# A fused eight-core audio tower: the last attention in compact form, a new order in the state-space part, and a weight product in eight parts

**Profile.** How to read it: one execution, slowest core, us unless ns; L and a number is a source line. 1 busy time by engine, 2 the same in 40 slices (tenths; PEclk the granted TensorE clock), 3 DMA queues, 4 the chain that set the end, 5 groups by cost and what they waited for, 6 DMA issues and landing times.

```text
span 368.1 us, 5704 instructions; the slowest of 8 cores (362.1 to 368.1 us)
## 1 busy us (share of the span) xinstructions
PE 299.6 (81%) x2149; PEld 210.6 (57%) x2149; DVE 221.9 (60%) x476; ACT 146.9 (40%) x412; POOL 17.6 (5%) x32
## 2 busy tenths in 40 slices
PE   0335665987796799789988789999988899989997
PEld 0000022233132236379977777688988688979997
DVE  0354879778878884346876745944886573236121
ACT  2000013321421442427464246915793445337553
POOL 2000000000000000030001000610000001000000
PEclk9965699699699899999999999999999969999999
DMA  8999999999999999975991392000168300003881
GB/s 211 314 344 313 349 345 342 338 337 323 337 335 343 340 340 332 315 272 162 313 317 44 96 284 93 0 2 2 43 193 240 100 0 2 0 2 108 276 265 47
DMA packets 16301, 77.45 MB, mean 210 GB/s; under 512 B 1809, under 2 KB 2321, under 8 KB 15378
## 3 DMA queue, kind: packets, MB, share of 16 engines
q1 hardware_dynamic: 16274, 77.09, 64.4%
HBM read 77.02 MB, written 0.07 MB: 209 GB/s over the span
## 4 chain that ended last, share of the span: by engine, by line
PE 47%; DMA 27%; DVE 14%; ACT 8%; issue 3%; POOL 0%; SPq 0%; DVEq 0%; ACTq 0%
PE banks L179 46%; DMA big<-tok_w 24%; DVE big L257 5%; DMA wslot<-ffn 3%; ACT big L1294 2%; ACT big L728 2%; DVE big L1322 1%; ACT weights L483 1%; DVE eg L1094 1%; ACT big L1302 1%; DVE stat L296 0%; POOL big L1268 0%; PE banks L326 0%; SPq L223 0%; DVE xT L309 0%
## 5 line engine op out<-in xcount | busy, mean ns | idle before, releaser
L257 DVE TENSOR_TENSOR big<-big,weights 128x1536 f32<-128x1536 f32 (+1 forms) x54 | 90.8, 1697 | 39.2 <-DMA big<-tok_w 38.5
L179 PE MATMUL banks<-big,side 128*32 128x512 f32 (+1 forms) x330 | 65.6, 688 | 47.2 <-DVE big L257 47.1
L179 PE MATMUL banks<-weights 128*128 128x128 f32 (+6 forms) x556 | 74.5, 363 | 2.7 <-ACT weights L483 2.3
L179 PEld LDWEIGHTS banks<-weights 128*128 128x128 f32 (+2 forms) x556 | 52.2, 170 | 32.2 <-issue 28.9
L179 PEld LDWEIGHTS banks<-big,side 128*32 128x32 f32 x330 | 10.8, 116 | 81.6 <-DVE big L257 66.5
L179 PE MATMUL banks<-wslot,hid 128*128 128x128 f32 x324 | 42.8, 276 | 0.9 <-DVE zN L760 0.5
L179 PE MATMUL banks<-xT,wslot 128*128 128x128 f32 x280 | 37.9, 280 | 4.2 <-DVE hid L746 2.3
L179 PEld LDWEIGHTS banks<-wslot,hid 128*128 128x128 f32 x324 | 39.3, 192 | 1.4 <-DVE hid L746 0.6
L179 PEld LDWEIGHTS banks<-xT,wslot 128*128 128x128 f32 x280 | 33.8, 192 | 6.1 <-DVE hid L746 2.8
L179 PE MATMUL banks<-big 128*128 128x128 f32 (+5 forms) x182 | 28.1, 317 | 0.8 <-DVE big L1017 0.4
L179 PEld LDWEIGHTS banks<-big 128*128 128x128 f32 (+2 forms) x182 | 22.7, 185 | 5.3 <-issue 2.8
(11 more groups left out here) (365 smaller groups left out, 332.9 us busy)
## 6 DMA issues: line engine op xcount, KB each, us to landing
big<-tok_w SPq DMA_DIRECT2D x51, 768.0 KB, 15.4
wslot<-ffn SPq DMA_DIRECT2D x36, 512.0 KB, 5.7
weights<-pack SPq DMA_DIRECT2D x3, 1193.5 KB, 22.5
wslot<-ffn SPq DMA_DIRECT2D x9, 384.0 KB, 8.8
weights<-pack SPq DMA_DIRECT2D x1, 2934.5 KB, 16.6
weights<-tok_m SPq DMA_DIRECT2D x1, 1728.0 KB, 15.9
weights<-pack SPq DMA_DIRECT2D x1, 1194.0 KB, 10.4
weights<-pack SPq DMA_DIRECT2D x1, 1116.0 KB, 11.9
```

What stands on the lines that cost most here:

```text
L179: return nc.tensor.matmul(o, l, r, start=start, stop=stop, skip_group_check=True, **kw)
L257: o.tell(V.tensor_tensor(w, w, m.unsqueeze(2).to_broadcast([128, n, ET, D]), ALU.mult), "tok_masked")
```

**Starting point.**

| what | before |
|---|---|
| time, median of 3 runs | 371.19 us (369.52 to 372.62) |
| the profiled execution's own time | 369.94 us |
| span of its slowest core (core 1) | 368.1 us |
| spans of the cores | 362.1 to 368.1 us |
| busy TensorE, VectorE, ScalarE, GpSimd | 299.6, 221.9, 146.9, 17.6 us |
| DMA traffic from 235 to 251 us, and from 290 to 328 us | 1 GB/s or less |
| granted clock, core 1 | 0.935 |

**Task.**

```python
xc = silu(conv(xi) + conv_b)                 # depthwise, 4 taps
dt, Bp, Cp = split(xc @ x_proj_w.T)
dt = softplus(dt @ dt_proj_w.T + dt_proj_b)
dA, dBx = exp(dt[..., None] * A), dt[..., None] * Bp * xc[..., None]
h = dA_t * h + dBx_t;  y_t = einsum(h, C_t)  # for each step t
y = (ys + xc * D_param) * silu(z)            # then a causal softmax attention on y
```

```python
x = x + conv(x) + conv_b                     # depthwise, 4 taps
k = ln(mlp(x)) * normk_g + normk_b;  q = ln(x @ Wq.T) * normq_g + normq_b
v_hat = v + mlp(v);  eta = softplus(mlp(x)) * 0.1;  alpha = sigmoid(mlp(x))
y_t = mem @ q_t;  kn = k_t / |k_t|;  err = mem @ kn - v_hat_t
mem = mem @ (alpha * I - eta * outer(kn, kn)) - eta * outer(err, kn)
out = y @ out_W.T + out_b
```

**Change tried.** GpSimd's product of the convolution's taps with the input weights, one instruction of 1024 columns, becomes eight of 128, each behind one expert of the layer before. In the state-space part the diagonal matrix that brings in B is made in four parts, and the step sizes are ahead of it on TensorE; the term with D is a product with a diagonal matrix in TensorE's sum; all eight quarters are summed by TensorE, GpSimd weighs five of them and VectorE three; the copies of queries and keys are on two engines, and the softmax takes a minimum of negated scores. In the last attention the convolution reads the turned norm from PSUM and has its residual in the last tap; the keys are computed ahead of eta, alpha and queries; the decays are built as a table of 128 rows by 8 heads by 16 steps and spread over the blocks by VectorE; the queries' scale and shift are put on behind their turn; and the solve has three levels, with the last factor (1+M^8) applied to the queries' products.

```diff
-            if c != 5:
+            if c not in (5, 6):
...
-            pool.wait_ge(*done("logits", 2))
-            o.tell_step(Q.tensor_tensor(wconv[:, :, :, :], W("a2_cw").rearrange("p (c d k) -> p c d k", c=2, d=4),
-                                        W("a2_in", 0, 256).rearrange("p (c k) -> p c k", c=2).unsqueeze(2).to_broadcast([128, 2, 4, 128]),
-                                        ALU.mult), "a2_wconv")
+            for x in range(8):
+                c, d = x // 4, x % 4
+                pool.wait_ge(*done("ffn_down", FIRST[1] + x + 1))
+                last = Q.tensor_tensor(wconv[:, c, d, :], W("a2_cw", x * 128, (x + 1) * 128), W("a2_in", c * 128, (c + 1) * 128),
+                                       ALU.mult)
+            o.tell_step(last, "a2_wconv")
...
+            for c in range(2):
+                mm(bank(5 + c, 0, 128), W("a2_dtb", c * 128, (c + 1) * 128), ones1[:, :], True, False)
...
             o.tell(last, "a2_c4")
-            for c in range(2):
-                last = mm(bank(5, 0, STATES), half(xcv, c), W("a2_xp", c * 40 + 8, c * 40 + 8 + STATES), c == 0, c == 1)
-            o.tell(last, "a2_bT")
-            for c in range(2):
-                mm(bank(6 + c, 0, 128), W("a2_dtb", c * 128, (c + 1) * 128), ones1[:, :], True, False)
             pe.wait_ge(*done("a2_dtl"))
             for c in range(2):
-                last = mm(bank(6 + c, 0, 128), W("a2_dtw", c * 128, (c + 1) * 128), dtl, False, True)
+                last = mm(bank(5 + c, 0, 128), W("a2_dtw", c * 128, (c + 1) * 128), dtl, False, True)
             o.tell(last, "a2_dt")
+            for c in range(2):
+                last = mm(bank(7, 0, STATES), half(xcv, c), W("a2_xp", c * 40 + 8, c * 40 + 8 + STATES), c == 0, c == 1)
+            o.tell(last, "a2_bT")
             pe.wait_ge(*done("a2_cm"))
...
             o.tell(last, "a2_cbc")
...
-            pe.wait_ge(*done("a2_hc", 1))
-            state_sum(0, 0, True, False)
+            pe.wait_ge(*done("a2_cs", 4))
             pe.wait_ge(*done("a2_hc", 2))
+            pe.wait_ge(*done("a2_diagD"))
+            mm(bank(0, 0, 128), diagD[:, 0, :], half(xcv, 0), True, False)
+            state_sum(0, 0, False, False)
             state_sum(0, 1, False, False)
             pe.wait_ge(*done("a2_hp", 1))
-            o.tell(state_sum(0, 2, False, True), "a2_ysum")
+            state_sum(0, 2, False, False)
             pe.wait_ge(*done("a2_hp", 2))
-            state_sum(1, 0, True, False)
+            o.tell(state_sum(0, 3, False, True), "a2_ysum")
+            mm(bank(1, 0, 128), diagD[:, 1, :], half(xcv, 1), True, False)
             pe.wait_ge(*done("a2_hp", 3))
+            state_sum(1, 0, False, False)
+            pe.wait_ge(*done("a2_hp", 4))
             state_sum(1, 1, False, False)
+            pe.wait_ge(*done("a2_hp", 5))
+            state_sum(1, 2, False, False)
             pe.wait_ge(*done("a2_hc", 3))
-            state_sum(1, 2, False, False)
-            pe.wait_ge(*done("a2_hc", 4))
             o.tell(state_sum(1, 3, False, True), "a2_ysum")
             pe.wait_ge(*done("a2_mcopy2"))
...
-            o.step(weigh(0, 2, 1))
-            o.step(weigh(0, 3, 2))
-            o.tell(Q.tensor_tensor(quarter(dB[0], 2), quarter(dB[0], 2), quarter(dB[0], 3), ALU.add), "a2_hp")
+            o.tell(weigh(0, 2, 1), "a2_hp")
+            o.tell(weigh(0, 3, 2), "a2_hp")
             o.tell(weigh(1, 0, 3), "a2_hp")
             o.tell(weigh(1, 1, 4), "a2_hp")
+            o.tell(weigh(1, 2, 4), "a2_hp")
 
         def a2_act(act, o):
+            for c in range(2):
+                last = A.activation(diagD[:, c, :], W("ident"), ACT.Copy, scale=W("a2_d", c, c + 1))
+            o.tell(last, "a2_diagD")
...
-            o.tell(V.tensor_tensor(diag.rearrange("p (s n) -> p s n", n=P), W("ident").unsqueeze(1).to_broadcast([128, STATES, P]),
-                                   bank(5, 0, STATES).unsqueeze(2).to_broadcast([128, STATES, P]), ALU.mult), "a2_diag")
-
+
+            def diagonal(q):
+                return V.tensor_tensor(quarter(diag, q).rearrange("p (s n) -> p s n", n=P), W("ident").unsqueeze(1).to_broadcast([128, 4, P]),
+                                       bank(7, 4 * q, 4 * q + 4).unsqueeze(2).to_broadcast([128, 4, P]), ALU.mult)
+
+            o.tell(diagonal(0), "a2_diag")
+            o.tell(diagonal(1), "a2_diag")
             dve.wait_ge(*done("a2_l"))
             o.tell_step(V.scalar_tensor_tensor(out=c2(dt), in0=dtz, scalar=0.0, in1=c2(nab), op0=ALU.max, op1=ALU.add), "a2_dt_ready")
             dve.wait_ge(*done("a2_xc", 2))
             o.tell(V.tensor_tensor(dtx, dt, xcv, ALU.mult), "a2_dtx")
+            o.tell(diagonal(2), "a2_diag2")
             for c in range(2):
                 dve.wait_ge(*done("a2_dtxT", c + 1))
                 o.tell(V.tensor_copy(half(dtxT, c), bank(4 + c, 0, 128)), "a2_turned")
+            o.tell(diagonal(3), "a2_diag3")
...
-                for q in (2 * c, 2 * c + 1):
+                for q in ((0, 1), (3,))[c]:
                     dve.wait_ge(*done("a2_scan", 4 * c + q + 1))
                     o.tell(V.tensor_tensor(quarter(dB[c], q), quarter(dA[c], q), bank(q), ALU.mult), "a2_hc")
             for c in range(2):
                 dve.wait_ge(*done("a2_ysum", c + 1))
-                o.step(V.scalar_tensor_tensor(out=half(ym, c), in0=half(xcv, c), scalar=W("a2_d", c, c + 1),
-                                              in1=bank(c, 0, 128), op0=ALU.mult, op1=ALU.add))
                 if c == 0:
                     dve.wait_ge(*done("a2_zg"))
-                o.tell(V.tensor_tensor(half(ym, c), half(ym, c), half(zg, c), ALU.mult), "a2_ym")
+                o.tell(V.tensor_tensor(half(ym, c), bank(c, 0, 128), half(zg, c), ALU.mult), "a2_ym")
+            dve.wait_ge(*done("a2_qk"))
+            o.tell(V.tensor_copy(half(qk2, 1), bank(7, 0, 128)), "a2_kcopy")
             dve.wait_ge(*done("a2_s"))
-            o.step(V.scalar_tensor_tensor(out=at2, in0=bank(6, 256, 384), scalar=128.0 ** -0.5, in1=W("causal_add"),
-                                          op0=ALU.mult, op1=ALU.add))
-            o.step(V.tensor_reduce(sm2[:, 0:1], at2, AX_X, ALU.max))
-            o.tell(V.tensor_scalar(sm2[:, 1:2], sm2[:, 0:1], -1.0, None, ALU.mult), "a2_shift")
+            o.step(V.scalar_tensor_tensor(out=at2, in0=bank(6, 256, 384), scalar=-(128.0 ** -0.5), in1=W("causal_add"),
+                                          op0=ALU.mult, op1=ALU.subtract))
+            o.tell(V.tensor_reduce(sm2[:, 1:2], at2, AX_X, ALU.min), "a2_shift")
...
-            keep_warm(10, bank(1, 0, 128))
+            keep_warm(7, bank(1, 0, 128))
...
-            o.tell(mm(bank(2), x3, W("a3_wq")), "a3_q")
+            mm(bank(2, 0, 256), x3, W("a3_wq", 0, 256))
             pe.wait_ge(*done("a3_silu"))
+            o.tell(mm(bank(3), sk, W("a3_k1")), "a3_k")
             mm(bank(7, 128, 136), se, W("a3_e1"))
             o.tell(mm(bank(7, 136, 144), sa, W("a3_a1")), "a3_ea")
-            o.tell(mm(bank(3), sk, W("a3_k1")), "a3_k")
             for f in range(4):
                 last = mm(bank(1, f * 128, (f + 1) * 128), W("a3_v1", f * 128, (f + 1) * 128), sv)
             o.tell(last, "a3_vT")
-            pe.wait_ge(*done("a3_vTcopy"))
-            for f in range(4):
-                last = mm(bank(4, 0, 128, rows=64), W("a3_h2", f * 64, (f + 1) * 64), vT3[:, f, :], f == 0, f == 3)
-            o.tell(last, "a3_h")
-            pe.wait_ge(*done("a3_la"))
-            o.tell(mm(bank(7, 256, 264), W("incl01"), la3[:, 0, :]), "a3_cum")
+            o.tell(mm(bank(2, 256, 512), x3, W("a3_wq", 256, 512)), "a3_q")
+            mm(bank(4), sv, W("a3_v1"), True, False)
             pe.wait_ge(*done("a3_kk"))
             for g in range(4):
                 last = nc.tensor.transpose(bank(5, g * 128, (g + 1) * 128), tile(kw, g), W("ident"))
             o.tell(last, "a3_turnk")
-
-            pe.wait_ge(*done("a3_masks", 2))
-            for x in range(2):
-                for b in range(4):
-                    mm(bank(x, b * 128, (b + 1) * 128), la3[:, 0, 2 * b + x:2 * b + x + 1].to_broadcast([128, 128]), W("strict01"),
-                       True, False)
-                    last = mm(bank(x, b * 128, (b + 1) * 128), ident16[:, :], mask16[:, :], False, True)
-                o.tell(last, "a3_cex")
+            pe.wait_ge(*done("a3_vTcopy"))
+            for f in range(4):
+                last = mm(bank(0, 0, 128, rows=64), W("a3_h2", f * 64, (f + 1) * 64), vT3[:, f, :], f == 0, f == 3)
+            o.tell(last, "a3_h")
+            pe.wait_ge(*done("a3_las"))
+            o.tell(mm(bank(7, 256, 384), W("after01"), las), "a3_after")
...
-            pe.wait_ge(*done("a3_hsilu"))
-            mm(bank(4), sv, W("a3_v1"), True, False)
-            o.tell(mm(bank(4), sh3, W("a3_h1"), False, True), "a3_v")
+            pe.wait_ge(*done("a3_qraw"))
+            for g in range(4):
```

(216 more changed lines are left out.)

77 lines of the change are left out of this document (24 added, 53 removed), and 26 rows, old and new, of tables (LINES, l3).

**After the run.** New time over old: 0.988, so faster.

The changed kernel takes 366.45 us (median of 6 runs) where the kernel before takes 371.38. The ratio, which leaves out the runs in which the cores of one die ran longer at a lower granted clock (two of the six, at 392 and 395 us, and one of the kernel before, at 397), is 0.988, with a 95% interval of 0.9844 to 0.9915: between 3.2 and 5.8 us less, 4.5 in the middle. The profiled execution's own time is 364.81 us. The forecast was 364.2, range 360.5 to 368, so the time fell inside, with a gain about two thirds of the one forecast.

What follows compares the result with a forecast made beforehand. Cores hold their weights and wait on chains between TensorE, VectorE and ScalarE. Gains 1.2 + 0.8 + 0.65 + 4.5 = 7.1, about 7.6 with the solve's 0.5, less 0.6 for handovers: 371.2 becomes 364.2 us, range 360.5 to 368.

Steps and rivals of the forecast that it cites:

- handovers not counted: Whole kernel: 0.6 us taken off the summed gain of about 7.6 us for handovers between engines left out of the count.
- GpSimd's product: Second layer's experts: in eight parts, its stall falls on instructions with slack; 1.2 us gained, not 1.9.
- State-space part: State-space part: step sizes sooner, longer TensorE sums, three instructions fewer behind them; 0.8 us gained in sum.
- the first term: State-space part: step sizes come some 0.6 us sooner, the diagonal no longer being one block ahead of them.
- the last by some 0.3: State-space part, behind the sums: one VectorE instruction, one small one and one copy leave the chain; credited some 0.9 us.
- Last attention: Last attention: 0.65 us from the convolution, 4.5 us before the solve and 0.5 us in the solve; 5.6 us gained.
- The sixteen mask products: Last attention, before the solve: they and eight exponentials become one product and one exponential, counted within the 4.5 us.
- The solve: Last attention: of 17.88 us, a level and squares go, a product, a turn and handovers come in; 0.5 us less.
- The convolution's term: Last attention: the convolution is two instructions shorter, 0.65 us gained.
- Keys: Last attention: computed ahead of eta and alpha, they come about 2 us sooner, within the 4.5 us.
- The feared way to the other side: Last attention's solve: idle TensorE brings half clock, 10 us of it adding about 9 us, ending near 373; slower 0.04.

**Why the forecast was right in direction and range, and too large in size.**

The kernel became faster by a ratio of 0.988 (0.9844 to 0.9915), about 4.5 us of 371.4, where 7.0 were forecast (7.6 by its terms, less 0.6 for handovers not counted; 364.2 us, range 360.5 to 368; measured 366.45). The main cause of the outcome is two pieces of about equal weight. GpSimd's weight product no longer holds VectorE at the start of the second layer's experts: that stage fell from 20.12 to 18.19 us as the mean of the cores. And the last attention fell from 39.00 to 37.03 us on cores at full clock. With the product alone in eight parts the experts' stage took 18.01 us (the time 371.95 against 373.25 us for the kernel before on the same chip, ratio 0.9968, 0.993 to 1.0006, which alone would show nothing); with the attention alone changed the attention took 37.03 us and the time was 372.05 against 373.25 us (0.9951, 0.9916 to 0.9985).

**GpSimd's product, forecast 1.2 us, measured 1.9 as the mean of the cores and 1.7 at full clock.** The mechanism was right: beside the product of 2.35 us a VectorE instruction on two columns took 2.05 us, and TensorE waited 1.92 us. In the changed kernel that instruction takes 0.23 us. The term was sized too low, because it took off 0.7 us for parts that might still hold VectorE. One of the eight does, and TensorE waits for it, but it costs only 0.13 us (the gate's instruction takes 0.42 us instead of 0.28). So 1.82 less 0.13 is 1.69 us, which is the difference between the quickest cores, 19.32 and 17.63 us; the rest of the 1.9 goes with 3.4 us at half clock in this stage on two of eight cores of the kernel before, and on none of the changed kernel. That the product was cut was not what counted: whole, but started behind the fourth expert, it left the stage at 18.07 us, with three VectorE instructions that read from PSUM running beside it at their usual 0.42 and 0.35 us. The Trainium skill, page "SBUF — State Buffer", section "SBUF: two separate sides", says that the port pair which VectorE and GpSimd share is "an exclusive lock, not a bandwidth split", and that VectorE's instructions in a two-port mode, or with two SBUF inputs against a GpSimd instruction that reads SBUF, compete for it. The trace agrees: the two-column instruction from SBUF was held to the product's end, 2.05 us, and those with an operand in PSUM were not, 0.42 and 0.35 us. To work from SBUF is not enough to be held: a one-column instruction from SBUF took 0.15 us beside the same product. What makes the difference between these two was not tested.

**State-space part, forecast 0.8 us, measured 0.42.** The step sizes were ready 7.48 us behind the norm instead of 7.88, so 0.4 us sooner, where 0.6 was forecast. The sums on TensorE grew from 7.31 to 7.83 us, where about 8 was forecast, and the last of them now ends 24.10 us behind the norm instead of 23.88. What stands behind them to the next norm, where instructions were taken out, takes 6.39 us instead of 7.03, 0.64 less; the forecast's sum credits it with some 0.9. The mechanism held; the first term was too large by 0.2 us and the last by some 0.3. With this part left as it was and the other changes made, one at a time, it stayed at 30.9 us; no run changed it alone or took its terms apart.

**Last attention, forecast 5.6 us, measured 2.0 at full clock and 2.6 as the mean of the cores.** Here the forecast failed, in three of its terms.

- The forecast took 17.3 us from the input ready to the solve, from which 4.5 were to go. They were read from core 1, and that core ran at a granted clock of 0.50 for some 6.8 us of it. On a core at full clock the same piece took 14.63 us, so 2.6 us of it were clock. After the change it takes 12.87 us: 1.76 us less, not 4.5. That 12.87 is close to 17.3 less 4.5 is luck: of the difference 2.6 us is clock, 1.35 is the keys' and 0.4 all the rest, where the forecast had 2 for the keys and 2.5 for the rest. Of eight cores of the kernel before, three had such a spell and five had none (stage 39.00 or 39.01 us).
- The sixteen mask products were counted as time saved. At full clock they were off the path: with the eight float32 ones taken out of the kernel before (two of every three of their instructions in the trace), the stage took 38.88 us on cores at full clock instead of 39.00, since the eight exponentials waited for VectorE's norms of the keys and would have waited as long without them. On core 1, at half clock, they did hold four of the exponentials, by 0.43 us.
- The solve was to become 0.5 us shorter and became 0.54 us longer, 18.45 us instead of 17.91. A level is gone, but the turn of the second group moved into it and the last factor is now a product, a sum on VectorE and a wait; the trace shows these, no run took them apart.

The convolution's term was right: 0.65 us forecast, 0.68 measured. Keys came 1.35 us sooner, counted from the input, not 2, and from the keys to the solve it is 0.4 us less (7.24 for 7.65): there the one product and one exponential in place of sixteen and eight, less the two spreads on VectorE, brought little. What decides the start of the solve now is in part TensorE's own queue: with the queries' turn moved behind the values' product the stage took 36.84 us on every core, 0.19 less. The rest of that chain was not taken apart.

**The clock.** The feared way to the other side, half clock through the solve, did not come: in the changed kernel no core leaves full clock in the attention. Across the profiles, 6 of 24 cores with the old attention untouched had a spell there and none of 24 with the new one, warming products in place. In the kernel before that is worth the 0.6 us between 2.0 and 2.6. All six spells began 7.8 to 8.5 us behind the norm, in or at most 0.5 us behind a wait of TensorE of 0.69 us; the new order has no wait at that place. But the cores without a spell have the same wait, and no run took it out alone, so what keeps the new attention at full clock is not shown. The danger itself was real: without the warming products ahead of the stage all eight cores ran it at half clock for 20 to 29 us, it took 45.3 to 48.8 us, and the time was 378.41 us. The Trainium skill, page "TensorE: Matmul & The Clock Gate", section "What's actually happening", puts it as "the default state is throttled, and activity releases the throttle"; the trace agrees with the fall there, in or within 1 us of a wait of 4.35 us, and with the eventual rise under work.

**What was luck.** The time fell inside the range although the attention's term was 3.6 us too large at full clock. The 0.6 us taken off for handovers not counted and the 0.5 us by which the product's term was too small made up for some of it; neither was reasoned to do so. At full clock the three pieces come to 4.1 us (1.7, 0.4 and 2.0), near the 4.5 measured.

Two stages that the change does not touch moved too, the third layer's experts by -0.58 us and the start by +0.35; their cores spread over some 3.7 us each in the one profiled execution of the kernel before, so the change is not credited with either. Of the -0.58, more than half is one core of the kernel before that had 3.4 us at half clock there (39.87 us; the seven others 37.17, against 36.93 after).

**What to carry to other kernels.**

Before a stage is costed from the slowest core, read the granted clock of that stage on every core and cost it on one at full clock; a piece that holds a spell at half clock promises time that the change will not bring. Count an instruction as saved only if the one that waits for it had nothing later to wait for, and remember that taking away the products that keep TensorE busy ahead of a stage can cost the clock, here 8 to 12 us of the stage. A GpSimd product beside VectorE wants a place where VectorE works from PSUM; whether it is whole or cut matters less.

**What was not expected of the hardware.**

- GpSimd's product of 2.35 us left VectorE instructions with a PSUM operand quite alone (0.42 and 0.35 us) and a one-column one from SBUF as well (0.15 us), and held a two-column one from SBUF for 2.05 us, to its own end.
- TensorE at half clock, busy in all of every 4 us window from 288 to 308 us, did not get its full clock back for 20 us and more; in the kernel before the spells in the attention ended after 3.4 to 6.9 us.
- The spells do not follow from TensorE's work in the stage alone: cores 0 and 1 of the kernel before run the same instructions at the same distances for 7.8 us behind the norm, and then one falls to half clock for 6.8 us and the other does not.
